# Causal attention: the out-projection behind the first portion of the values instead of ahead of it

### What is the reference?

```python
x = L0_attn_x                       # (16, 256, 128): 16 batches, 256 tokens, 128 channels
...
def _L1_attn_ref(x, Wq, Wk, Wv, Wo, bo, denom_bias):
    h, hd = 16, 8                   # heads, size of a head
    q = split_heads(x @ Wq.T); k = split_heads(x @ Wk.T); v = split_heads(x @ Wv.T)
    sim = einsum('bhid,bhjd->bhij', q, k) / sqrt(hd)
    sim = where(causal_mask, neg, sim)
    exp_sim = exp(sim - max(sim))
    denom = sum(exp_sim) + exp(denom_bias)
    out = einsum('bhij,bhjd->bhid', exp_sim / denom, v)
    return out @ Wo.T + bo
```

### What does the change do?

At unit 2 of a batch, the call of `values` (first portion) and the block with `project` change places. The waits, the operations and their operands stay the same. The order of the other engines stays the same.

```diff
                         scores(n, par, u)
                         if u == 0 and left:
                             qk(n + 1, 1 - par)
+                        if u in A.KEYS_AT and age:
+                            values(n - 1, 1 - par, u)
                         if u == 2 and age == 3:
                             if left:
                                 pe.wait_ge(A.k_ready, n + 2)
                             project(n - 3, 1 - par)
-                        if u in A.KEYS_AT and age:
-                            values(n - 1, 1 - par, u)
                         if u == 4 and left:
                             v(n + 1, 1 - par)
```

### What did one profiled run look like?

One profiled execution on the slowest core, in us unless ns is written; L12 is line 12 of the kernel. 1 busy time (PEld: TensorE's weight loads), 2 busy tenths in 40 slices (PEclk: granted clock), 3 DMA queues, 4 the chain that ended last, 5 costly groups with the idle time before them and its releaser, 6 DMA issues.

```text
span 768.2 us, 22486 instructions
## 1 busy us (share of the span) xinstructions
PE 581.0 (76%) x9280; PEld 435.7 (57%) x9280; DVE 469.7 (61%) x1126; ACT 414.3 (54%) x1074; POOL 211.3 (28%) x242
## 2 busy tenths in 40 slices
PE   4962599678889711999527898967888988889963
PEld 4842488556777511888413222246767767767752
DVE  6620499721212100799695675848899899898881
ACT  3620377324233500577134575657787888887760
POOL 5167200000000278211182000022234434434414
PEclk9975699789999955799756899989999999999996
DMA  9311200004232121000002232300000000000000
GB/s 280 89 42 51 82 4 1 2 1 128 81 110 81 37 52 40 3 3 2 2 0 55 52 85 55 82 2 2 3 10 9 8 14 7 7 14 7 9 15 21
DMA packets 27473, 29.73 MB, mean 39 GB/s; under 512 B 4881, under 2 KB 19218, under 8 KB 27410
## 3 DMA queue, kind: packets, MB, share of 16 engines
q1 hardware_dynamic: 25362, 24.64, 12.0%
q0 software_dynamic: 2048, 4.20, 1.9%
HBM read 12.84 MB, written 9.70 MB: 29 GB/s over the span
## 4 chain that ended last, share of the span: by engine, by line
PE 60%; DVE 18%; issue 13%; ACT 5%; POOL 2%; DMA 1%; DVEq 0%; POOLq 0%; ACTq 0%
PE ps L797 10%; PE ps L685 8%; PE ps L776 6%; PE ps L866 6%; DVE BIG L1319 6%; DVE MX L1308 5%; PE ps L887 4%; PE ps L858 3%; PE ps L903 3%; PE ps L645 2%; PE ps L697 2%; ACT BIG L1091 2%; PE ps L705 2%; PE ps L665 2%; PE ps L653 2%
## 5 line engine op out<-in xcount | busy, mean ns | idle before, releaser
L1031 ACT ACTIVATE PRS<-ps,MX 128x96 f32<-128x96 f32 (+7 forms) x512 | 150.1, 398 | 47.6 <-DVE MX L1308 47.0
L1308 DVE TENSOR_REDUCE MX<-ps 128x2 f32<-128x512 f32 (+7 forms) x256 | 100.8, 445 | 32.1 <-PE ps L781 30.4
L685 PE MATMUL ps<-kz,qy 64*128 64x64 f32 (+1 forms) x1024 | 76.4, 286 | 46.7 <-issue 45.2
L685 PEld LDWEIGHTS ps<-kz,qy 64*128 64x128 f32 x1024 | 76.1, 206 | 50.7 <-issue 48.0
L1319 DVE STREAM_TRANSPOSE BIG<-PRS 128x512 f32<-128x512 f32 (+7 forms) x256 | 101.8, 445 | 0.0
L776 PE MATMUL ps<-kz,qy 64*128 64x96 f32 (+7 forms) x1024 | 95.1, 321 | 4.5 <-ACT PRS L1031 2.3
L1259 DVE TENSOR_REDUCE MX<-ps 128x16 f32<-128x1024 f32 x32 | 38.4, 1201 | 94.7 <-PE ps L685 51.0
L776 PEld LDWEIGHTS ps<-kz,qy 64*128 64x128 f32 x1024 | 80.9, 192 | 20.2 <-issue 14.4
L517 POOL DMA_INDIRECT BIG<-y_rows,SLOT x32 | 30.3, 948 | 188.7 <-DMA y_rows<-GATES 179.3
L980 ACT ACTIVATE PRS<-PRS 128x960 f32<-128x960 f32 x32 | 32.2, 1006 | 68.7 <-DVE PRS L1265 68.4
L550 POOL TENSOR_TENSOR kz<-qkT,cf 128x512 f32<-128x512 f32 x16 | 16.7, 1041 | 190.8 <-ACT qkT L1022 190.8
(11 more groups left out here) (156 smaller groups left out, 1102.6 us busy)
## 6 DMA issues: line engine op xcount, KB each, us to landing
BIG<-BIG SPq DMA_DIRECT2D x48, 128.0 KB, 2.3
BIG<-in_L_ffn_W_dram SPq DMA_DIRECT2D x16, 256.0 KB, 3.5
xin_rows<-zeros SPq DMA_DIRECT2D x1, 2688.0 KB
BIG<-xin_rows SPq DMA_DIRECT2D x8, 336.0 KB, 5.2
y_rows<-GATES SPq DMA_DIRECT2D x8, 336.0 KB, 2.9
X<-in_L_attn_x_dram SPq DMA_DIRECT2D x4, 512.0 KB, 6.7
out_dram<-OB SPq DMA_DIRECT2D x16, 128.0 KB, 1.8
b<-in_L_ffn_b_dram SPq DMA_DIRECT2D x1, 512.0 KB, 4.7
```

The source lines that it names most:

```text
L685: last = pe.matmul(PS[slot][:, i, 64 * (j + 1) - kn:64 * (j + 1)], q, kz[r:r + 64, par, u, k0:k0 + kn], start=False, stop=True, skip_group ...
L1031: last = act.activation(PR1[:, 2 * slot + i, at:at + kn], PS[slot][:, i, at:at + kn], ACT.Exp, bias=MX[:, 2 * slot + i, j:j + 1])
L1308: a = dve.tensor_reduce(MX[:, 2 * slot:2 * slot + 2, j:j + 1], PS[slot][:, :, at:at + kn], AX.X, ALU.max, negate=True)
```

### How fast was the old version?

| | before |
|---|---|
| time, median of 3 runs | 770.28 us (769.98 to 773.79) |
| the profiled execution | 770.03 us, span 768.2 us |
| TensorE matmuls busy (PE) | 581.0 us, 76% |
| weight loads busy (PEld) | 435.7 us, 57% |
| VectorE busy (DVE) | 469.7 us, 61% |
| ScalarE busy (ACT) | 414.3 us, 54% |
| GpSimd busy (POOL) | 211.3 us, 28% |

### What did the forecast say?

The prediction took one loop between TensorE and VectorE to set the time of a steady batch. It summed 770.3 + 8.5 (projection on the loop) + 2 (clock falls) = 781 us, range 775 to 795.

### Faster or slower?

New time over old: 1.0241, so slower.

| | before | after |
|---|---|---|
| time, median of 8 runs | 770.29 us (769.35 to 773.79) | 789.13 us (787.32 to 791.14) |
| the profiled execution | 770.03 us, span 768.2 us | 787.19 us, span 785.4 us |

The kernel became slower: the ratio is 1.0241, with a 95% interval from 1.022 to 1.0261, or 18.8 us. The spans of the two profiled executions differ by 17.2 us, and that is what the traces can account for.

What follows compares the result with a forecast made beforehand.

Steps and rivals of the forecast that it cites:

- the loop is closed by VectorE's last transpose: Ahead of the values: their first portion still waits for VectorE's last transposes after the exchange, so nothing is gained there.
- The wait for the copied q and k: In the gap ahead of the values: the wait becomes harmless, but it was in the gap before too.
- the projection costs 0.65 us in each of 13 batches: Behind the values: the projection, formerly free, delays scores 3, 4 and 5 and so VectorE; 13 x 0.65 = 8.5 us.
- VectorE's wait for the scores of unit 5: Before VectorE's reductions: a 1.01 us wait; VectorE catching up in it was one way to no loss, 771 us.
- ScalarE, which takes the projection's result, adds nothing: After ScalarE's exponentials of unit 2, at 651.0 us: the result would be about ready, so nothing was added.
- one or two more falls of the clock: Gap ahead of the values, grown to 2.15 us: TensorE's clock falls once or twice more, 2 us in all.
- The price of one fall: From one batch to the next: a fall of the clock costs 1.5 us, 15.86 us against 14.33.
- in each batch: Gap ahead of the values: the case of one further fall of the clock per batch, adding some 20 us.
- a warning: Batch at 548 us of the kernel before: no projection in its gap, and slow scores, 1.58 us for x8.

### Why was the prediction right in direction and range, and what it mis-sized?

The prediction said 781 us, in a range of 775 to 795 us, and the kernel took 789.13 us against 770.29 us (ratio 1.0241, 1.022 to 1.0261). The loss has two parts of about equal size, and the prediction had both, one right and one far too small. The sum missed by 8 us; the result lies in the range because the range was wide, and no sum of the prediction led to its upper end. Below, a period is the time from the first portion of the values in one batch to the first portion in the next, and the clock falls in a batch when the granted clock drops from 1.00 (2.4 GHz) to 0.50 (1.2 GHz) around that portion.

**The main cause.** The projection lengthens the loop between TensorE and VectorE that sets the period by 0.64 us per batch, where it used to be done in idle time, and the idle time that it leaves behind, some 2.2 us in one piece, lets the chip drop TensorE's clock to half in 8 of 13 batches instead of 2. Over the 12 periods from batch 3 to batch 15 the trace grew from 173.20 us to 190.02 us, by 16.8 us. Of these 12 x 0.64 = 7.7 us are the longer period with the clock full (14.94 us against 14.30), and the other 9.1 us are six further falls at some 1.5 us. The projection of the thirteenth batch adds about 0.7 us. That is 17.5 us for a span that grew by 17.2 us; batch 3 itself started 0.3 us earlier. The rest up to 18.8 us, the difference of the medians, is in executions without a trace.

**Step: the loop is closed by VectorE's last transpose, so the values start no earlier. Right.** After the change the first portion starts 0.1 us behind the transposes, as before, with 2.21 us of idle time ahead of it. The wait for the copied q and k, 1.17 us ahead of the projection before the change, had cost nothing: it ended while TensorE would have been idle in any case.

**Step: the projection costs 0.65 us in each of 13 batches, 8.5 us. Right.** The chain of the kernel after has 0.64 us for it, the period with the clock full grew by 0.64 us, and 13 of them are 8.3 us. It is not hidden by VectorE's wait for the scores of unit 5, since VectorE waits there for the same TensorE work; that wait is still 1.01 us. With the projection's products executed twice behind the first portion, a period with the clock full grew by another 0.48 us, so there is no slack even for more.

**Step: ScalarE, which takes the projection's result, adds nothing. Right.** Where the clock is full it finds the result ready; in a slow batch it waits 1.06 us for it, and after that it still waits 1.73 us for VectorE's maxima. What the late projection keeps ScalarE waiting can't be what cost the rest of the time: with it still behind the values, and only a copy of its products put into the gap, the kernel took 779.28 us on a chip where the kernel before took 772.02 us.

**Step: one or two more falls of the clock, 2 us. This term was mis-sized: six more, about 9 us.** The price of one fall was right (1.5 us). The count was a guess between "as before" and "in each batch", and the time for "in each batch" was too high: eleven falls more at 1.5 us are 17 us, not 20. The trace of before held a warning, which the prediction named and did not use: of the two earlier batches that have nothing in that gap, one had scores of 1.58 us instead of 0.85. Two batches are few, but their rate of one in two was a better start than one in ten; for 13 batches it gives about six or seven falls and a time near 786 us.

**How the experiments show that the gap makes the falls.** With the changed order and a copy of the projection's four matmuls in the gap, the clock fell in 3 of 13 batches instead of 8, and the 12 periods took 182.51 us instead of 190.02, although TensorE had more to do. With the old order and the projection cut to one product of 8 columns (a single call of matmul, which leaves out most of the result), the clock fell in 5 of 13 batches instead of 2, and the 12 periods took 177.88 us instead of 173.20, although TensorE had less to do. With that same small product behind the first portion instead of ahead of it, so that the gap was wholly empty, it fell in 8 of 13. The longer period alone is not the reason: periods of 14.93 us with a filled gap had 3 falls, periods of 14.63 us with an empty one had 8. Nor is it chance in one trace: all four executions with the filled gap (777.06 to 783.12 us) were shorter than all eight of the changed kernel (787.32 to 791.14 us).

The traces also show when the clock fell, read in stretches of 0.1 us. In the changed kernel it fell 0.3 to 1.2 us after the start of the first portion, behind 2.1 to 2.2 us of idle time and although TensorE was busy again; six of the eight falls came 0.5 us or more after the start. In the kernel before and in the one with the filled gap none came so late: their five falls came 0.0, 0.0, 0.1, 0.2 and 0.3 us after the start. As far as these few falls show, it is the late ones that the projection in the gap keeps away. Half of it does not: with that, six of nine falls came 0.4 to 1.1 us after the start. The clock can also fall inside the gap: with the products twice behind the first portion it did so once 0.35 us ahead of the start, and with the product of 8 columns, in either place, it did so in the last batch (1.7 and 1.9 us ahead) and then stayed low for twice as long.

The Trainium skill (TensorE: Matmul & The Clock Gate, Part 1: The HAM clock gate) says that a hardware monitor halves the array's clock by how busy TensorE has recently been, and that this monitor runs freely and does not start with the kernel. The granted clock of 0.50 agrees with the first. With the second it agrees that the same gap is followed by a fall in one batch and by none in the next, and that the moment of the fall wanders. In the changed kernel the clock fell 0.5 us after the start in one batch (657.1 us for a start at 656.58), 1.0 us in the next (674.17 for 673.13) and not at all in the third. That pattern, two batches with a fall and one without, stands three times in a row, from 608.73 to 737.50 us. With the products twice behind the first portion the moment moved by only 0.1 to 0.3 us from batch to batch: it came 0.8 to 1.2 us after the start in five batches running, then one batch had no fall, and then six had it again. So the length of the period decides, together with what stands in the gap, how many batches have a fall, and 8 falls became 11 when the period grew by 0.48 us behind an equally empty gap.

**What stays open.** Between the full projection in the gap, which helps, and half of it, which does not, no run shows where the effect begins. One product of 8 columns in the gap, which is less work than half of the projection, had 5 falls against 9; its period is shorter (14.31 us against 14.96), so the two cannot be compared by the gap alone. The stages ahead of the causal attention also differed: batch 3 came between 561.9 and 570.7 us in the traces of kernels that are the same up to there, and no run explains this. With the product of 8 columns in the gap batch 3 came 4.5 us later than in the kernel before, and 3.5 us of these arose in the windowed attention between 257 and 385 us (127.1 us against 123.6).

### What carries over to other kernels?

An operation that sits in another engine's shadow has two values: the time that it takes there is free, and it keeps TensorE active. Before moving work out of an idle gap, price both: its duration on the path it moves to, and the further falls of the clock, with the rate of falls read from those iterations of the same trace whose gap is already empty, few as they may be. A short filler in a gap that can't be closed may pay for itself, but half a filler can do nothing, so measure it at full size first.

### What did the runs show of the hardware?

- Idle gaps of 2.1 to 2.2 us ahead of a burst, once per 14.9 us, were enough to bring TensorE from 2.4 to 1.2 GHz in 8 of 13 batches; gaps of 1.17 and 0.27 us with 0.71 us of matmuls between them did so in 2 of 13.
- A fall costs 1.5 to 1.7 us per batch here (period 16.5 us against 14.9, 15.9 against 14.3, 16.6 against 14.9). Three times the clock stayed low for twice as long; the one of these whose period was measured cost 3.1 us (17.71 us against 14.63).
- The moment of the fall wanders against the work: in one trace, with the same gap of 2.1 to 2.2 us in each batch, it came between 0.35 us before the start of the burst and 1.2 us behind it, or not at all.
- More matmuls made the program faster: the same kernel with a useless copy of the projection in the gap took 182.51 us for 12 batches, without it 190.02 us.
- A second projection right behind the first lengthened the period by 0.48 us, the first by 0.64 us.
